# The count of edges per source, taken out of the accumulated row and scattered with addition on its own

## The diff under test

Accumulator rows have 128 columns (512 bytes) instead of 129 (516 bytes), and a second table of one word per row holds the count. The keys phase reduces the matrix of equal sources to the number of edges of the same source in the tile. In the relational phase GpSimd gets a fourth step, `counts`, with lag 2 behind `mean`: four scatters with addition of one word per row, each waiting for the one before. The output phase loads the count by a transfer of its own. The accumulator is zeroed by one transfer from a tile of its full size, the count table by another. Cut to its core:

```diff
@@ -147,6 +147,7 @@
         "coef": sb("coef", [P, T, BASES]),
+        "same": sb("same", [P, T]),
@@ -180,7 +181,8 @@
         t[f"d{r}"] = d(f"d{r}", (EP, C))
-    t["acc"] = d("acc", (EP + P, C + 1))
+    t["acc"] = d("acc", (EP + P, C))
+    t["cnt"] = d("cnt", (EP + P, 1))
     return t
@@ -226,7 +228,8 @@
         COEF = sb("coefs", [100, BASES])
-        ZT = sb("zt", [P, (EP + P) * (C + 1) // P // 3])
+        ZT = sb("zt", [P, T + 1, C])
+        SAME = sb("same", [P, J])
         PS = ctx.enter_context(nc.psum_tensor("q_ps", [P, 512], F32))
@@ -237,7 +240,7 @@
         ident_t = w["ident"][0:T, 0:T]
-        ZN = 3
+        ZN = 2
@@ -271,10 +274,9 @@
-            flat = t["acc"].rearrange("(p n) c -> p (n c)", p=P)
-            n = flat.shape[1] // ZN
-            for z in range(ZN):
-                eng.dma_start(flat[:, z * n:(z + 1) * n], ZT[:, 0:n]).then_inc(s_zero, 16)
+            eng.dma_start(t["acc"].rearrange("(p n) c -> p n c", p=P), ZT[:, :, :]).then_inc(s_zero, 16)
+            with nc.allow_non_contiguous_dma(reason="one word a row"):
+                eng.dma_start(t["cnt"].rearrange("(p n) o -> p (n o)", p=P), ZT[:, 0, 0:T + 1]).then_inc(s_zero, 16)
             eng.wait_ge(s_zero, 16 * ZN)
@@ -334,7 +336,7 @@
             done(v.memset(ZERO[:, :], 0.0))
-            done(v.memset(ZT[:, :], 0.0))
+            done(v.memset(ZT[:, :, :], 0.0))
             eng.wait_ge(s_pool, 6)
@@ -399,7 +401,7 @@
-            STEPS = 5
+            STEPS = 7
@@ -409,10 +411,13 @@
                 eng.wait_ge(s_loop, b * STEPS + 1)
+                v.tensor_reduce(SAME[:, :], EQ[:, :, :], AX.X, ALU.add).then_inc(s_loop, 1)
+                eng.wait_ge(s_loop, b * STEPS + 2)
                 v.tensor_tensor(EQ[:, :, :], EQ[:, :, :], UPPER[:, None, :].to_broadcast([P, J, P]), ALU.mult).then_inc(s_loop, 1)
-                eng.wait_ge(s_loop, b * STEPS + 2)
+                v.tensor_scalar(cols(k["same"]), SAME[:, :], 0.0, None, ALU.add).then_inc(s_loop, 1)
+                eng.wait_ge(s_loop, b * STEPS + 4)
                 v.tensor_reduce(DUP[:, :], EQ[:, :, :], AX.X, ALU.max).then_inc(s_loop, 1)
-                eng.wait_ge(s_loop, b * STEPS + 3)
+                eng.wait_ge(s_loop, b * STEPS + 5)
                 v.tensor_scalar(cols(TL), DUP[:, :], -1.0, 1.0, ALU.mult, ALU.add).then_inc(s_loop, 1)
@@ -1661,6 +1666,9 @@
         CF = sb("cf", [P, GE, J, BASES])
+        SM = sb("same", [P, GE, J])
+        AX_ = ctx.enter_context(nc.sbuf_tensor(pre + "acc_ix", [P, GE, J], I32))
+        s_same, s_cnt = sem("same"), sem("cnt")
         nb = Norms(nc, ctx, pre + "nb", w)
@@ -1708,7 +1716,16 @@
-            stream(eng, (lambda b, g: ends.gather(eng, b, g), 0), (lambda b, g: nb.invert(eng, b, g), 1), (mean, 2))
+            def counts(b, g):
+                wait(eng, s_same, b + 1)
+                for j in range(J):
+                    wait(eng, s_cnt, (b * J + j) * 16)
+                    carry_waits(eng, w)
+                    eng.indirect_dma_start(out=t["cnt"], out_offset=bass.IndirectOffsetOnAxis(ap=AX_[:, g, j:j + 1], axis=0),
+                                           in_=SM[:, g, j:j + 1], in_offset=None, compute_op=ALU.add).then_inc(s_cnt, 16)
+
+            stream(eng, (lambda b, g: ends.gather(eng, b, g), 0), (lambda b, g: nb.invert(eng, b, g), 1), (mean, 2), (counts, 2))
+            eng.wait_ge(s_cnt, 16 * T)
@@ -1733,6 +1750,10 @@
                 v.tensor_scalar(CF[:, g, :, :], tiles_of(k["coef"], b), 0.0, None, ALU.add).then_inc(s_coef, 1)
+                wait(eng, s_cnt, (b - GE + 1) * (16 * J))
+                carry_waits(eng, w)
+                v.tensor_scalar(SM[:, g, :], tiles_of(k["same"], b), 0.0, None, ALU.add)
+                v.tensor_scalar(AX_[:, g, :], tiles_of(k["acc_ix"], b), 0.0, None, ALU.add).then_inc(s_same, 1)
                 v.tensor_tensor(SEL[:, g, :, :], KB[:, g, :, :], tiles_of(k["dst_col"], b)[:, :, None].to_broadcast([P, J, P]), ALU.is_equal).then_inc(s_sel, 1)
@@ -1858,15 +1878,15 @@
         SEL = sb("sel", [P, GE, J, P])
-        MS = sb("ms", [P, GE, J, M])
-        TOT = sb("tot", [P, GE, J, M])
+        MS = sb("ms", [P, GE, J, C])
+        TOT = sb("tot", [P, GE, J, C])
         nb = Norms(nc, ctx, "e_nb", w)
...
         PG, PM, PZ, PD = (ps(n, [P, J, C]) for n in "pg pm pz pd".split())
-        PO = [ps(f"po{n}", [P, 2, 256]) for n in range(2)]
-        s_ix, s_tp, s_ht, s_pg, s_nm, s_gt, s_sel, s_diff, s_abs, s_nh, s_ms, s_po, s_tot, s_z, s_d, s_one, s_acc = (
-            sem(n) for n in "ix tp ht pg nm gt sel diff abs nh ms po tot z d one acc".split())
+        PO = [ps(f"po{n}", [P, 2, C]) for n in range(2)]
+        s_ix, s_tp, s_ht, s_pg, s_nm, s_gt, s_sel, s_diff, s_abs, s_nh, s_ms, s_po, s_tot, s_z, s_d, s_acc = (
+            sem(n) for n in "ix tp ht pg nm gt sel diff abs nh ms po tot z d acc".split())
         s_kb = [sem(f"kb{g}") for g in range(GE)]
@@ -2025,13 +2044,12 @@
                     wait(eng, s_po, b * 2 + q + 1)
-                    nc.scalar.activation(TOT[:, g, 2 * q:2 * q + 2, :], PO[q][:, :, 0:M], ACT.Copy).then_inc(s_tot, 1)
+                    nc.scalar.activation(TOT[:, g, 2 * q:2 * q + 2, :], PO[q][:, :, :], ACT.Copy).then_inc(s_tot, 1)
...
         def _(eng):
-            eng.wait_ge(s_one, 1)
@@ -2067,7 +2085,7 @@
                     for n in range(2):
-                        last = nc.tensor.matmul(PO[q][:, n, 0:M], SEL[:, g, 2 * q + n, :], MS[:, g, 2 * q + n, :], start=True, stop=True)
+                        last = nc.tensor.matmul(PO[q][:, n, :], SEL[:, g, 2 * q + n, :], MS[:, g, 2 * q + n, :], start=True, stop=True)
                     last.then_inc(s_po, 1)
@@ -2102,6 +2119,8 @@
                 eng.dma_start(SZ[:, g, :, :], block_rows(t["sz"], b)).then_inc(s_load[g], 16)
+                with nc.allow_non_contiguous_dma(reason="one word a row"):
+                    eng.dma_start(CN[:, g, :, :], block_rows(t["cnt"], b)).then_inc(s_load[g], 16)
@@ -2128,8 +2147,8 @@
                 v.tensor_scalar(IX[:, g, :], tiles_of(k["out_s_ix"], b), 0.0, None, ALU.add).then_inc(s_ix, 1)
-                wait(eng, s_load[g], (b // GE + 1) * 48)
-                v.tensor_scalar(CN[:, g, :, :], ACC[:, g, :, C:M], 1.0, None, ALU.max).then_inc(s_cnt, 1)
+                wait(eng, s_load[g], (b // GE + 1) * 64)
+                v.tensor_scalar(CN[:, g, :, :], CN[:, g, :, :], 1.0, None, ALU.max).then_inc(s_cnt, 1)
                 wait(eng, s_cnt, b * 2 + 1)
...
```

More of the change, by code:

```diff
@@ L1841, in edge_messages @@
 def edge_messages(nc, w, k, t, r, out):
-    M = C + 1
     MAP, HOLD, ACC, OUT = range(4)
@@ L1945, in _ @@
             v = nc.vector
-            v.memset(MS[:, :, :, C:M], 1.0).then_inc(s_one, 1)
             def index(b, g):
@@ L1992, in messages @@
                 wait(eng, s_po, (b - GE + 1) * 2)
-                v.tensor_tensor(MS[:, g, :, 0:C], PM[:, :, :], w["be_row"][:, None, :].to_broadcast([P, J, C]), ALU.add).then_inc(s_ms, 1)
+                v.tensor_tensor(MS[:, g, :, :], PM[:, :, :], w["be_row"][:, None, :].to_broadcast([P, J, C]), ALU.add).then_inc(s_ms, 1)
             stream(eng, (stats, 2), (apply, 2), (index, 0), (select, 2), (combine, 2), (messages, 2))
@@ L2082, in edge_outputs @@
         IX = sb("ix", [P, GE, J], I32)
-        ACC = sb("acc", [P, GE, J, M])
+        ACC = sb("acc", [P, GE, J, C])
         GT = sb("gt", [P, GE, J * C])
@@ L2151, in turn @@
             def turn(b, g):
-                wait(eng, s_load[g], (b // GE + 1) * 48)
+                wait(eng, s_load[g], (b // GE + 1) * 64)
                 wait(eng, s_s, before(b, g) + 1)
                 for j in range(J):
-                    last = nc.tensor.transpose(PT[g % 2][:, j, :], ACC[:, g, j, 0:C], w["ident"][:, :])
+                    last = nc.tensor.transpose(PT[g % 2][:, j, :], ACC[:, g, j, :], w["ident"][:, :])
                 last.then_inc(s_tp, 1)
```

## The program it belongs to

```python
def _L1_gnn_ref(h, norm, src, dst, rel_type, basis_weights, coefficients, loop_weight):
    ...
    hb = jnp.einsum('ni,bio->bno', h, basis_weights)
    c_e = coefficients[rel_type]
    msg = c_e[:, 0, None] * hb[0][src]
    for b in range(1, num_bases):
        msg = msg + c_e[:, b, None] * hb[b][src]
    agg = jax.ops.segment_sum(msg, dst, num_segments=n_nodes)
    node_repr = agg * norm
    node_repr = node_repr + loop_message
    return jax.nn.relu(node_repr)
...
def _L3_gnn_ref(features, edge_index, W_neigh, b_neigh, W_edge, b_edge, W_lin, b_lin):
    ...
    dst = edge_index[0]
    src = edge_index[1]
    h = features @ W_neigh.T + b_neigh
    h_src = h[src]
    edge_feats = jnp.abs(h[dst] - h_src)
    new_h = jnp.concatenate([h_src, edge_feats], axis=-1) @ W_edge.T + b_edge
    seg_sum = jax.ops.segment_sum(new_h, dst, num_segments=n)
    cnt = jax.ops.segment_sum(jnp.ones((dst.shape[0],), jnp.float32), dst, num_segments=n)[:, None]
    s = (h + seg_sum) / jnp.maximum(cnt, 1.0)
    z = jnp.concatenate([features, s], axis=-1) @ W_lin.T + b_lin
    return z
```

## Baseline

| what | before |
|---|---|
| median of three executions | 4,000.84 us (3,999.55 to 4,001.23) |
| the profiled execution, its span | 3,999.19 us, 3,997.5 us |
| mean granted clock of TensorE | 0.776 |
| busy: PE, DVE, ACT, POOL | 2424.7, 2634.6, 1614.8, 2447.7 us |
| relational phase (`r_` tiles), from its first load to its last store | 2339.5 to 2715.4 us |
| edge-message phase, first and last scatter into the accumulator | 3206.5 to 3832.0 us |
| output phase (`o_` tiles), first and last load of accumulator rows | 3844.8 to 3963.9 us |
| keys phase: the block loop on VectorE; the 100 map scatters on GpSimd | 58.2 to 158.7 us; 57.3 to 188.9 us |
| keys phase: reduction over the matrix of equal sources | 25 of 0.69 us |
| keys phase: memset of the zero tile, 128 x 4343 | 3.68 us |

### Its profile

How to read it: one execution, slowest core, us unless ns; L and a number is a source line. 1 busy time by engine, 2 the same in 40 slices (tenths; PEclk the granted TensorE clock), 3 DMA queues, 4 the chain that set the end, 5 groups by cost and what they waited for, 6 DMA issues and landing times. The chain is left out here.

```text
span 3997.5 us, 58030 instructions
## 1 busy us (share of the span) xinstructions
PE 2424.7 (61%) x12785; PEld 1881.7 (47%) x12785; DVE 2634.6 (66%) x8269; ACT 1614.8 (40%) x3627; POOL 2447.7 (61%) x2121
## 2 busy tenths in 40 slices
PE   2248989889986657557565647774636443444334
PEld 2225766666775545445454535444535332332223
DVE  5448989888986769448646968885769633333333
ACT  0049989899984632332232223233421121222200
POOL 3688656655736844654563655556814488888756
PEclk9989999999997755785686568997766666666665
DMA  3411223323303534444564533333413333332344
GB/s 92 138 51 38 78 86 109 91 86 91 103 33 99 139 92 132 132 111 126 133 172 120 147 100 97 97 81 96 113 40 111 104 74 73 74 73 65 58 124 144
DMA packets 562693, 392.13 MB, mean 98 GB/s; under 512 B 50670, under 2 KB 496023, under 8 KB 562067
## 3 DMA queue, kind: packets, MB, share of 16 engines
q1 hardware_dynamic: 506450, 343.10, 29.2%
q0 software_dynamic: 56000, 46.29, 6.2%
HBM read 263.83 MB, written 151.69 MB: 104 GB/s over the span
## 5 line engine op out<-in xcount | busy, mean ns | idle before, releaser
L778 POOL TENSOR_TENSOR a_rs<-a_ve,w_neg_half 128x16 f32<-128x16 f32 x113 | 330.1, 2922 | 251.6 <-DVE a_ve L714 251.3
L1119 POOL DMA_INDIRECT p_ends_state<-t_d,p_ends_ix x300 | 313.4, 1045 | 140.9 <-issue 79.9
L804 ACT ACTIVATE a_nr<-a_xb,a_nm,a_rs 128x128 f32<-128x128 f32 x882 | 370.1, 487 | 26.0 <-POOL a_nm L780 26.0
L1629 PE MATMUL c_ps<-c_ms,c_sel 128*128 128x129 f32 (+1 forms) x800 | 257.0, 422 | 190.5 <-DVE c_ms L1572 190.5
L866 PE MATMUL a_ps<-w_ident,a_nr 128*128 128x128 f32 x1568 | 246.7, 281 | 133.4 <-ACT a_ht L812 60.2
L1330 PE MATMUL p_pm<-w_aug,p_ht 128*128 128x130 f32 (+1 forms) x1600 | 291.0, 354 | 56.0 <-DVE layer_src L1246 38.2
L1610 ACT ACTIVATE c_sum<-c_ps 128x129 f32<-128x129 f32 (+1 forms) x400 | 111.7, 279 | 504.9 <-PE c_ps L1633 502.2
L866 PEld LDWEIGHTS a_ps<-w_ident,a_nr 128*128 128x128 f32 x1568 | 180.9, 144 | 281.4 <-issue 241.5
L874 PE MATMUL a_ps<-a_ht,w_aug 128*128 128x512 f32 x588 | 309.8, 611 | 2.7 <-DVE a_ht L681 2.7
L1330 PEld LDWEIGHTS p_pm<-w_aug,p_ht 128*128 128x128 f32 x1600 | 270.5, 258 | 80.9 <-issue 36.2
L1629 PEld LDWEIGHTS c_ps<-c_ms,c_sel 128*128 128x128 f32 x800 | 205.5, 313 | 213.8 <-issue 147.8
(11 more groups left out here) (333 smaller groups left out, 7106.9 us busy)
## 6 DMA issues: line engine op xcount, KB each, us to landing
t_s<-p_ends_state SPq DMA_DIRECT2D x100, 256.0 KB, 3.9
c_kb<-t_dst_row SPq DMA_DIRECT2D x100, 256.0 KB, 3.6
a_xa<-in_x SPq DMA_DIRECT2D x98, 256.0 KB, 3.5
out<-a_xb SPq DMA_DIRECT2D x98, 256.0 KB, 2.2
c_a<-t_d SPq DMA_DIRECT2D x75, 256.0 KB, 3.0
t_d<-c_a SPq DMA_DIRECT2D x75, 256.0 KB, 2.4
p_ends_state<-t_s SPq DMA_DIRECT2D x75, 256.0 KB
p_ends_state<-t_d SPq DMA_DIRECT2D x75, 256.0 KB
```

Source lines behind the costliest of these rows:

```text
L778: nc.gpsimd.tensor_tensor(RS[:, z, :], VE[:, z, :], w["neg_half"][:, None, 0:J].to_broadcast([P, LNS, J]), ALU.pow).then_inc(s_rstd.sem, 1)
L804: last = nc.scalar.activation(NR[k][:, T.at(NORM[k], 2), cols(j)], normed_rows(T, k)[:, cols(j)], ACT.Identity, bias=NM[:, T.at(1, SHORT), ...
L1119: eng.indirect_dma_start(out=self.A[:, g, SRC, j, :], out_offset=None, in_=self.t[self.dst_table], in_offset=bass.IndirectOffsetOnAxis(ap= ...
L1629: nc.tensor.matmul(PS[j][:, 0:M], SEL[:, g, j, :], MS[:, g, j, :], start=True, stop=False)
```

## A guess before measuring

The closed GpSimd-VectorE loop was taken to set the relational period, 14.0 us per block. Relational +370 us, keys +8, output +10 and edge -20 on the earlier kernel's time gave 4,370 us, range 4,280 to 4,460.

## Measured

The edit cost 18.1% of the run time.

| | before | after |
|---|---|---|
| median of eight executions | 4,001.04 us (3,998.59 to 4,006.78, and one of 4,534.50) | 4,726.69 us (4,717.88 to 4,735.75) |
| ratio after to before, 95% interval | | 1.181 (1.180 to 1.183) |
| profiled execution, its span | 3,999.19 us, 3,997.5 us | 4,717.43 us, 4,715.7 us |
| mean granted clock of TensorE | 0.776 | 0.732 |
| relational phase and its end: first load of its tiles to the first update of the next phase | 2339.5 to 2746.7, 407.2 us | 2335.9 to 3468.5, 1132.6 us |

The kernel became slower by 18.1%, where 4,370 us was forecast. The span grew by 718.2 us, and the relational phase alone by 725.4 us; all the rest together gave back 7 us. The one execution of the kernel before at 4,534.50 us is a slow one; the ratio is taken from the fast ones alone.

What follows compares the result with a forecast made beforehand.

Steps and rivals of the forecast that it cites:

- GpSimd's new work goes into the period one for one: Relational phase: work put on GpSimd lengthens the 14.0 us period of its closed loop with VectorE by its full length.
- The two small copies on VectorE: Relational phase: two added VectorE copies of 0.17 us each, in the other half of the loop.
- The landing of a four-byte scatter: Relational phase: issue to landing of one count scatter with four-byte rows, estimated at 3.9 us, waited for before the next.
- 3 x 4.2 + 1.9 = 14.5 us per block: Relational phase: cost of four ordered scatters per block on GpSimd, with 3.9 us landing and 0.3 us per gap.
- forecast to grow by 370 us: Relational phase: 25 blocks at 14.9 us each, +370 us.
- The landing of 2.9 to 19.7 us, median 4.3: Today's scatter with addition: time from issue to landing as read from the profile, the basis for the 3.9 us estimate.
- the addition, rather than rows of 516 bytes, makes the issue of the accumulator's scatter long: Edge phase: addition explains 1.62 us issue against a plain gather's 1.00 us; held likelier, two in three.
- the -20 us averaged in for it: Edge phase: average gain, from 60 us back if 516-byte rows lengthen the issue and nothing if the addition does.
- The +8 us of the keys phase: Keys phase: second reduction of 0.69 us per block and larger memset, mostly behind GpSimd's 100 map scatters, about +8 us.
- The +10 us of the output phase: Output phase: a fourth load of 512 four-byte pieces joins loads landing in 3.1 and 3.9 us, estimated +10 us.

## Looking back

### Why the prediction was wrong

The main cause of the measured slowdown is the three waits per block of four tiles for the landing of the count's scatter, which stand on GpSimd inside the loop that sets the relational phase's period. Each step from one scatter to the next takes 9.1 us (1.57 us issue and 7.5 us waiting). With the same hundred additions into four tables and no wait inside a block the kernel took 4,187.75 us instead of 4,726.69 us, beside 4,000.95 us for the kernel before: 539 us of the slowdown are the waits, 187 us the issues. That run leaves out the sum of the four tables.

- That GpSimd's new work goes into the period one for one: right. The wait for VectorE's degree was 133.7 us in total before and is 123.8 us after, so nothing was hidden in it, and the period rose from 14.06 us to 42.2 us by VectorE's starts and 42.9 us by GpSimd's. The two small copies on VectorE measured 0.17 us each, as taken.
- The landing of a four-byte scatter, taken as 3.9 us between the lowest and the median of the accumulator's scatter: this is the step that failed. With 0.3 us for the gap it made 4.2 us from one issue to the next; 9.1 us were measured. The sum 3 x 4.2 + 1.9 = 14.5 us per block should have been 3 x 9.1 + 1.9 = 29.2 us, against 28.1 to 28.9 us measured in the period. The relational phase, forecast to grow by 370 us, grew by 725 us; these 355 us are nearly all of the 357 us by which the kernel's time was missed.
- The landing of 2.9 to 19.7 us, median 4.3, that the prediction gave to the accumulator's scatter was misread. That row is on all transfers of the accumulator table, and no landing of a scatter is in it: the 2.9 us is a load of the output phase (2.9 to 5.4 us) and the 19.7 us a transfer that zeroes the table (9.6 to 19.7 us). After the change the scatter's own landing shows, with rows of 512 bytes: 3.2 us at the least, 3.4 us in the median, 5.3 us at the most. That the estimate of 3.9 us came near it was luck in part. Read rightly, the row would still have told nothing of single words side by side.
- Why it lands late: the words of one scatter stand side by side; about 113 of the 128 fill consecutive words of the table. With the words 16, 64 or 512 bytes apart and the same additions and waits the wait fell from 7.5 us to 2.9, 2.8 and 2.8 us and the kernel to 4,373.71, 4,371.15 and 4,368.15 us, which is the time that was forecast for words that stand side by side. At those distances the relational period is 14.5 to 14.9 us above that of before.
- The addition is not what lands late: plain writes of the same words into the same compact table waited 7.4 us, and the kernel took 4,663.73 us. Nor is it the size: rows of 512 bytes, added in the same place, waited 3.1 us (4,395.82 us).
- That the addition, rather than rows of 516 bytes, makes the issue of the accumulator's scatter long: right. With 512-byte rows it is 1614 ns (1622 before, medians), and without the addition the count's scatter fell from 1575 to 991 ns in the mean. So the -20 us averaged in for it did not come; the edge phase went from 625.5 to 622.4 us.
- The +8 us of the keys phase for a second reduction and a larger memset: 11 us came (the local chain's first update starts at 268.0 us, 256.9 before) and were given back in the local chain, whose last store left at 1238.7 us (1241.7 before). The local chain's granted clock was 0.99, 0.98 before; whether that is the whole of it was not tried.
- The +10 us of the output phase for a fourth load did not come: 152.4 us, 152.7 before, although the count's load, not that of `t_sz`, is now the one on the chain.

TensorE's granted clock in the relational phase fell from 0.90 to 0.63, that is from near 2.4 GHz to near 1.2 GHz for most of it, while TensorE's busy share there fell from 74% to 27% (272.0 of 1012.8 us). GpSimd's total wait for the degree did not grow with it (123.8 us, 133.7 before), so the lower clock does not explain the slowdown.

What stays open is why neighbouring words delay the completion. In the one scatter read of each kind the packets pass within a microsecond; the silence behind them is 5.8 us for words 4 bytes apart and 1.2 us for words 16 bytes apart. Distances between 4 and 16 bytes, and compact words scattered in another order, were not tried. So it is not told apart whether words harm each other that are less than 16 bytes apart, or whether a scatter's words may not all stand in 512 bytes (at 16 bytes of distance they take up 2 KB); and each distance also had a table of its own size. The Trainium skill, "DMA: Bandwidth & Descriptors", section "Specifications", states that below 512 bytes the engines read, modify and write. By that rule alone all single words should suffer alike; the runs show that words 16 bytes apart wait less (2.9 us) than full 512-byte rows (3.1 us), so size is not what decides here.

### What to carry to other kernels

A scatter that waits for its predecessor costs issue plus landing, in full, when its engine is inside the loop that sets the period; give each scatter of a block its own destination (the price of adding them up was not measured), or place other issues between them, as the edge phase does. Take the landing time from a transfer with the same layout of its destination, not only of the same kind: single words that fill consecutive addresses kept the next scatter waiting 4.6 us longer than the same words 16 bytes apart. And before rows are trimmed to make a scatter cheaper, see whether their width shows in the issue at all: 516 and 512 bytes issued in the same 1.6 us.

### What was not expected of the hardware

- A scatter of 128 single words, most of them into consecutive addresses, completes late with or without addition (7.5 and 7.4 us of waiting), and spreading the words by 16 bytes is enough (2.9 us).
- The late completion does not occupy GpSimd's queue: with four tables, four such scatters and the gathers behind them left the period at 21.4 us, though a scatter took 8.3 us to land.
- It does reach a transfer of another queue. SyncE's store of 256 KB, issued 1.2 us ahead of the first scatter of a block in the one read, landed in 4.2 us before the change (median of those that the trace resolves) and in 8.7 us with the compact table, 8.4 us with plain writes into it and 10.3 us with the four tables, but in 4.2 to 4.5 us with the words spread or with whole rows. No engine is seen to wait for it, and why it is late was not tried.
- The addition lengthens GpSimd's issue by 0.58 us (991 to 1575 ns, rows of 4 bytes). With addition the size of a row hardly shows: 1555, 1614 and 1622 ns in the median for 4, 512 and 516 bytes.
